# Second expert matmuls and t1 turns from split fp16 operands, with the steps in a new order

### Which function is being tuned?

```python
x = clip(batchnorm(conv3x3(sign(clip(batchnorm(conv3x3(sign(x), sign(w1))))), sign(w2)) + x))   # 32 x 128 x 28 x 28
t = tokens(x)                                    # 32 x 784 x 128
t = t + banded_additive_attention(layernorm(t))  # this sum is the kernel's t1
y = layernorm(t)
combine = top2_of_softmax(y @ router_w.T)        # 8 experts
out = y
for e in range(8):
    h = gelu(y @ w1[e] + b1[e])
    out = out + combine[:, e:e + 1] * (h @ w2[e] + b2[e])
x = from_tokens(t + out)
```

### Which lines change?

- 18 of the 64 `down` steps (experts 1, 4 and 6 of chains 2 to 7) become three fp16 passes: high weights with high product, low weights with high product, high weights with low product. A new ScalarE step `high_product` rounds the weighed tile to fp16, and a new VectorE step `low_product` subtracts it. The two halves of a tile lie in a ring of two slots.
- The weights w2 are split once, by `high_w2` on ScalarE and `low_w2` on GpSimd.
- In chains 2 to 7 `turn_t1` is made of two fp16 passes per tile, high and low part of t1 with `centre16`; the new steps `high_t1` (ScalarE) and `low_t1` (VectorE) make the parts.
- The whole list ORDER is another one. Its ends are shown.

```diff
--- before.py
+++ after.py
@@ -85,6 +85,10 @@
 POOL_ADDS = (2,5)
 SPREAD_RING = 3
 PIECES = 2
+SPLIT_T1 = (2, 3, 4, 5, 6, 7)
+SPLIT_RING = 2
+SPLIT_DOWN = ((2, 1), (2, 4), (2, 6), (3, 1), (3, 4), (3, 6), (4, 1), (4, 4), (4, 6), (5, 1), (5, 4), (5, 6), (6, 1), (6,
+              4), (6, 6), (7, 1), (7, 4), (7, 6))
 HIDDEN_RING, WEIGHED_RING = 6, 4
 BN_ACT = ((0, 1), (0, 3), (1, 0), (1, 1), (1, 2), (1, 3))
 BN_ORDER = tuple((b, j) for b in range(2) for j in range(4))
 ORDER = """
-    batch_norm 0 0, turn_windows 0 0, scale_w1 0 0, clip 0 0, turn_windows 0 1, clip 0 1, turn_windows 0 2,
-    turn_windows 0 3, queries 0 0, keys 0 0, batch_norm 0 1, batch_norm 0 2, clip 0 2, clip 0 3, batch_norm 0 3,
...
-    square_t1 1 3, down 5 4, copy_weights 1 2, down 5 5, gelu 5 4, down 5 6, up 6 4, up 6 5, gelu 5 5, gelu 5 6,
-    down 5 7, up 6 6, up 6 7, keep_weights 1 2, rest_weights 1 2, turn_weights 1 3, weigh 5 1, weigh 5 2, t1_sum
-    1 3, t1_var 1 3, down 6 0, down 6 1, down 6 2, widen 1 1, widen 1 2, weigh 5 3, weigh 5 4, t1_normalise 1 3,
-    weigh 5 5, weigh 5 6, top 1 3, up 7 0, gap 1 3, gelu 5 7, gelu 6 0, top_index 1 3, up 7 1, keep_x2 1 3,
-    t1_rstd 1 0, t1_rstd 1 1, chosen 1 3, down 6 3, gelu 6 1, high_x2 1 3, widen 1 3, gate 1 3, up 7 2, up 7 3,
-    tilt 1 3, weights 1 3, down 6 4, up 7 4, up 7 5, weigh 5 7, round_weights 1 3, weigh 6 0, down 6 5, weigh 6
-    1, rest_weights 1 3, finish 5 0, weigh 6 2, low_x2 1 3, gelu 6 2, gelu 6 3, gelu 6 4, weigh 6 3, weigh 6 4,
-    copy_weights 1 3, weigh 6 5, weigh 6 6, residual 1 3, weigh 6 7, weigh 7 0, weigh 7 1, finish 6 0, t1_rstd 1
-    2, weigh 7 2, weigh 7 3, down 6 6, weigh 7 4, down 6 7, gelu 6 5, up 7 6, gelu 6 6, keep_weights 1 3, up 7
-    7, down 7 0, down 7 1, gelu 6 7, down 7 2, down 7 3, down 7 4, gelu 7 0, gelu 7 1, gelu 7 2, gelu 7 3, down
-    7 5, down 7 6, weigh 7 5, weigh 7 6, weigh 7 7, down 7 7, finish 7 0, gelu 7 4, gelu 7 5, gelu 7 6, t1_rstd
-    1 3, gelu 7 7
+    turn_windows 0 0, scale_w2 0 0, turn_windows 0 1, batch_norm 0 0, scale_w1 0 0, clip 0 0, turn_windows 0 2,
+    batch_norm 0 1, turn_windows 0 3, batch_norm 0 2, queries 0 0, keys 0 0, batch_norm 0 3, batch_norm 1 0,
...
+    up 6 1, turn_x2 1 3, gelu 6 1, weigh 5 2, weights 1 2, round_weights 1 2, finish 4 0, t1_sum 1 3, up 6 2, up
+    6 3, logits 1 3, low_product 5 1, rest_weights 1 2, t1_var 1 3, weigh 5 3, weigh 5 4, weigh 5 5, down 5 4,
+    down 5 5, down 5 6, t1_normalise 1 3, weigh 5 6, weigh 5 7, low_product 5 4, low_product 5 6, keep_x2 1 3,
+    top 1 3, gap 1 3, top_index 1 3, chosen 1 3, up 6 4, up 6 5, turn_weights 1 3, tilt 1 3, weights 1 3, down 5
+    7, up 6 6, up 6 7, down 6 0, high_product 5 6, round_weights 1 3, gate 1 3, gelu 6 2, up 7 0, gelu 6 3, up 7
+    1, rest_weights 1 3, low_x2 1 3, weigh 6 0, copy_weights 1 3, finish 5 0, down 6 1, high_x2 1 3, weigh 6 1,
+    weigh 6 2, weigh 6 3, gelu 6 4, up 7 2, gelu 6 5, down 6 2, down 6 3, low_product 6 1, up 7 3, up 7 4,
+    keep_weights 1 3, down 6 4, weigh 6 4, gelu 6 6, weigh 6 5, weigh 6 6, high_product 6 1, low_product 6 4,
+    low_product 6 6, down 6 5, gelu 6 7, gelu 7 0, down 6 6, residual 1 3, down 6 7, t1_rstd 1 1, t1_rstd 1 2,
+    up 7 5, up 7 6, high_product 6 4, gelu 7 1, weigh 6 7, weigh 7 0, weigh 7 1, t1_rstd 1 3, gelu 7 2,
+    high_product 6 6, finish 6 0, gelu 7 3, gelu 7 4, low_product 7 1, high_product 7 1, gelu 7 5, down 7 0,
+    gelu 7 6, weigh 7 2, weigh 7 3, down 7 1, down 7 2, weigh 7 4, weigh 7 5, high_product 7 4, weigh 7 6,
+    high_product 7 6, up 7 7, low_product 7 4, low_product 7 6, down 7 3, down 7 4, down 7 5, down 7 6, gelu 7
+    7, weigh 7 7, down 7 7, finish 7 0
 """
...
@@ -196,7 +208,7 @@
 
 CONST_LOADS = 20
 
-POOL_WA, POOL_PADS, POOL_IDENT, POOL_ALL = 1, 2, 6, 20
+POOL_WA, POOL_PADS, POOL_IDENT, POOL_ALL = 1, 2, 6, 21
 
 
 def build(nc, x, w1, w2, gamma1, beta1, gamma2, beta2, Wt, Wx, bh, Wa, ba, router_w,
@@ -234,6 +246,7 @@
         ident = sb("ident", [P, P])
         ident16 = sb("ident16", [P, P], F16)
         centre = sb("centre", [P, P])
+        centre16 = sb("centre16", [P, P], F16)
         ident_bf = sb("ident_bf", [P, P], BF16)
         minus_high = sb("minus_high", [P, P], F16)
         ones = sb("ones", [P, WIN])
@@ -257,6 +270,7 @@
         b2rows = sb("b2rows", [STACK, 2])
         w1hl = sb("w1hl", [P, 2, EXPERTS, P], F16)
         w2f = sb("w2f", [P, EXPERTS, P])
+        w2hl = sb("w2hl", [P, 2, EXPERTS, P], F16)
         bnp = sb("bnp", [P, 4])
         bna = sb("bna", [P, 2, 2])
         bnv = sb("bnv", [P, 2, 5])
@@ -333,6 +347,9 @@
         spread, at = shared(arena, at, [P, SPREAD_RING, HALF * EXPERTS])
         hidden, at = shared(arena, at, [P, HIDDEN_RING, HALF])
         weighed, at = shared(arena, at, [P, WEIGHED_RING, HALF])
+        halves, at = shared(arena, at, [P, SPLIT_RING, 2 * HALF], F16)
+        t1h, at = shared(arena, at, [P, HALF], F16)
+        t1l, at = shared(arena, at, [P, HALF], F16)
         weights_d = nc.dram_tensor("token_weights", [CHAINS, EXPERTS, HALF], F32, kind="Internal").ap()
         assert at <= words_ab, (at, words_ab)
 
@@ -403,6 +420,7 @@
         s_wTok = sem("probs_t_ready")
         s_pv = sem("values_weighed")
         s_t1 = sem("t1_ready")
+        s_t1h, s_t1l = sem("t1_high_ready"), sem("t1_low_ready")
         s_t1T = sem("t1_transposed")
         s_sq2 = sem("t1_squares_ready")
         s_var2 = sem("t1_var_ready")
@@ -428,6 +446,8 @@
         s_spread = [[sem(f"token_weights_{i}_spread_{k}") for k in range(SPREAD_RING)] for i in range(PIECES)]
         s_weighed = sem("hidden_weighed")
         s_down = sem("down_done")
+        s_w2high, s_w2low = sem("expert_w2_high_ready"), sem("expert_w2_low_ready")
+        s_ph, s_pl = sem("product_high_ready"), sem("product_low_ready")
         s_fin = sem("half_finished")
 
         def img(pad):
@@ -446,6 +466,16 @@
         def sums_2(g, high):
 
             return g if high else LAST + g
+
+        def split_at(v):
+
+            k = SPLIT_DOWN.index((v // EXPERTS, v % EXPERTS))
+            return k, halves[:, k % SPLIT_RING, 0:HALF], halves[:, k % SPLIT_RING, HALF:]
+
+        def slot_before(k):
+
+            chain, expert = SPLIT_DOWN[k - SPLIT_RING]
+            return EXPERTS * chain + expert
 
         def quarters(bank, width):
             return lambda i: bank[:, i * width:(i + 1) * width]
@@ -598,6 +628,7 @@
             link(g_.tensor_scalar(minus_high[:, :], ident[:, :], -HIGH, None, ALU.mult))
             link(g_.memset(neg_half[:, :], -0.5))
             link(g_.tensor_scalar(centre[:, :], ident[:, :], 1.0 / P, None, ALU.subtract))
+            link(g_.tensor_copy(centre16[:, :], centre[:, :]))
 
             link(g_.affine_select(out=band01[:, :], in_=ones[0:TILE, :], compare_op=ALU.is_ge, fill=0.0,
                                   base=BACK - EDGE, pattern=[[1, WIN]], channel_multiplier=-1))
@@ -653,6 +684,9 @@
                 if name == "low_w1":
                     pool.wait_ge(s_w1, 2)
                     g_.tensor_tensor(w1hl[:, 1, :, :], w1f, w1hl[:, 0, :, :], ALU.subtract).then_inc(s_w1ok, 1)
+                if name == "low_w2":
+                    pool.wait_ge(s_w2high, 1)
+                    g_.tensor_tensor(w2hl[:, 1, :, :], w2f[:, :, :], w2hl[:, 0, :, :], ALU.subtract).then_inc(s_w2low, 1)
                 if name == "window_rstd":
                     pool.wait_ge(s_var[j], b + 1)
                     g_.tensor_tensor(rstd[:, n, :], lvar[j], neg_half[:, 0:HT], ALU.pow).then_inc(s_rstd[j], 1)
@@ -826,6 +860,12 @@
                         act.wait_ge(s_pv, n)
                     a_.activation(wideT.rearrange("p i t -> p (i t)"), first_bank(n)[:, 0:HT * TILE],
                                   ACT.Copy).then_inc(s_wTok, 1)
+                if name == "high_t1":
+                    k = SPLIT_T1.index(n)
+                    act.wait_ge(s_t1, n + 1)
+                    if k > 0:
+                        act.wait_ge(s_t1T, SPLIT_T1[k - 1] + 1)
+                    a_.activation(t1h, half_of(j, b), ACT.Copy).then_inc(s_t1h, 1)
                 if name == "square_t1":
                     act.wait_ge(s_t1T, n + 1)
                     if n > 0:
@@ -859,6 +899,16 @@
                         act.wait_ge(s_down, EXPERTS * (n - 2) + 1)
                     a_.activation(cTh[:, n % 2, :], first_bank(n)[0:STACK, 0:HALF], ACT.Copy).then_inc(s_cTh, 1)
 
+                if name == "high_w2":
+                    act.wait_ge(s_w2ok, 1)
+                    a_.activation(w2hl[:, 0, :, :], w2f[:, :, :], ACT.Copy).then_inc(s_w2high, 1)
+                if name == "high_product":
+                    v = EXPERTS * b + j
+                    k, high, low = split_at(v)
+                    act.wait_ge(s_weighed, v + 1)
+                    if k >= SPLIT_RING:
+                        act.wait_ge(s_down, slot_before(k) + 1)
+                    a_.activation(high, weighed[:, v % WEIGHED_RING, :], ACT.Copy).then_inc(s_ph, 1)
```

(120 more changed lines are left out.)

### What does the profiler show before the change?

How to read it: one execution, slowest core, us unless ns; L and a number is a source line. 1 busy time by engine, 2 the same in 40 slices (tenths; PEclk the granted TensorE clock), 3 DMA queues, 4 the chain that set the end, 5 groups by cost and what they waited for, 6 DMA issues and landing times.

```text
span 293.4 us, 4967 instructions; the slowest of 8 cores (288.3 to 293.4 us)
## 1 busy us (share of the span) xinstructions
PE 266.4 (91%) x1653; PEld 157.2 (54%) x1653; DVE 230.9 (79%) x573; ACT 201.2 (69%) x371; POOL 54.0 (18%) x70
## 2 busy tenths in 40 slices
PE   6499999998999999987856987999999899999976
PEld 3255555564555555546611645467676566766543
DVE  1458999998799999868999989699689377675633
ACT  1149899993579999996898499958656345555630
POOL 8200000005000000003577452410530021010000
PEclk9999999999999999999979999999999999999999
DMA  6999999100000000000000000425062415525180
GB/s 165 300 325 319 325 317 297 22 2 0 0 0 4 0 0 2 0 0 4 1 2 0 0 2 0 146 80 219 4 247 81 170 29 219 168 83 206 47 275 27
DMA packets 11786, 30.00 MB, mean 102 GB/s; under 512 B 2184, under 2 KB 5360, under 8 KB 11760
## 3 DMA queue, kind: packets, MB, share of 16 engines
q1 hardware_dynamic: 11760, 29.69, 30.8%
HBM read 27.98 MB, written 1.71 MB: 101 GB/s over the span
## 4 chain that ended last, share of the span: by engine, by line
PE 60%; DVE 12%; DMA 9%; ACT 8%; issue 6%; POOL 4%; DVEq 0%; SPq 0%; ACTq 0%; POOLq 0%
PE psX L1451 11%; PE psA L1261 9%; PE psF L1261 6%; PE psW L1261 6%; PE psX L1261 6%; DMA arena<-token_weights 4%; ACT arena L811 3%; DMA arena<-in_x_dram 3%; DMA token_weights<-arena 2%; POOL arena L495 2%; ACT arena L708 2%; PE psF L1360 2%; PE psW L1402 2%; PE psA L1395 2%; PE psA L1436 1%
## 5 line engine op out<-in xcount | busy, mean ns | idle before, releaser
L1451 PE MATMUL psX<-arena,w2f 128*128 128x392 f32 x128 | 48.2, 500 | 0.0
L708 ACT ACTIVATE arena<-arena 128x784 bf16<-128x784 f32 (+1 forms) x52 | 44.1, 847 | 0.4
L1215 DVE TENSOR_TENSOR arena<-arena 128x392 f32<-128x392 f32 x64 | 34.5, 567 | 9.9 <-DMA arena<-token_weights 6.8
L1261 PE MATMUL psA<-arena 128*128 128x392 f16 x144 | 28.4, 355 | 5.5 <-DVE arena L909 5.5
L1451 PEld LDWEIGHTS psX<-arena,w2f 128*128 128x128 f32 x128 | 22.7, 190 | 11.7 <-issue 1.4
L704 ACT ACTIVATE arena<-arena 128x784 f16<-128x784 f32 (+1 forms) x34 | 27.5, 810 | 0.4
L867 ACT ACTIVATE arena<-psX,rwT 128x392 f32<-128x392 f32 x32 | 18.7, 585 | 11.6 <-PE psX L1438 11.6
L867 ACT ACTIVATE arena<-psA,rwT 128x392 f32<-128x392 f32 x32 | 18.7, 583 | 11.1 <-PE psA L1438 7.1
L811 ACT ACTIVATE arena<-arena,bh 128x1568 f32<-128x1568 f32 x16 | 24.8, 1594 | 1.8 <-DVE arena L495 1.5
L1261 PE MATMUL psX<-arena 128*128 128x392 f16 x144 | 25.8, 333 | 0.1
L1261 PE MATMUL psF<-arena 128*128 128x392 f16 x144 | 25.8, 332 | 0.0
(11 more groups left out here) (203 smaller groups left out, 548.9 us busy)
## 6 DMA issues: line engine op xcount, KB each, us to landing
arena<-in_x_dram SPq DMA_DIRECT2D x16, 784.0 KB, 19.4
arena<-token_weights SPq DMA_DIRECT2D x16, 784.0 KB, 6.8
out_dram<-arena SPq DMA_DIRECT2D x8, 196.0 KB, 7.3
arena<-in_L_conv_w_dram SPq DMA_DIRECT2D x2, 576.0 KB, 12.8
w1f<-in_L_ffn_w_dram SPq DMA_DIRECT2D x1, 512.0 KB, 16.9
w2f<-in_L_ffn_w_dram SPq DMA_DIRECT2D x1, 512.0 KB, 16.6
token_weights<-arena SPq DMA_DIRECT2D x8, 12.2 KB
bh<-in_L_attn_bh_dram SPq DMA_DIRECT2D x4, 0.1 KB
```

What stands on the lines that cost most here:

```text
L708: return a_.activation(squares, v, ACT.Square, accum_out=sums[:, 1, n:n + 1])
L1215: v_.tensor_tensor(weighed[:, v % WEIGHED_RING, :], hidden[:, v % HIDDEN_RING, :], spread[:, b % SPREAD_RING, j * HALF:(j + 1) * HALF], AL ...
L1261: ins = mm(dst[:, b, 0:HALF], cw[:, c, k * P:(k + 1) * P], pad[:, b * ROWS + k // 3:b * ROWS + k // 3 + ROWS, k % 3:k % 3 + SIDE], start=( ...
L1451: mm(acc[:, 0:HALF], w2f[:, j, :], weighed[:, v % WEIGHED_RING, :], start=False, stop=(j == EXPERTS - 1)).then_inc(s_down, 1)
```

### How fast was the old version?

| | |
|---|---|
| time, median of 3 runs | 294.61 us (293.26 to 295.49) |
| the profiled execution's own time | 295.13 us |
| its span in the trace (slowest core) | 293.4 us |
| cores | 288.3 to 293.4 us |
| busy, TensorE matmul (PE) | 266.4 us, 91% |
| busy, VectorE (DVE) | 230.9 us, 79% |
| busy, ScalarE (ACT) | 201.2 us, 69% |
| busy, GpSimd (POOL) | 54.0 us, 18% |
| share of PE in the chain of work that ended last | 60% |

### What was predicted before the run?

The prediction took TensorE to bound the kernel from about 190 us. It summed 294.6 - 5.5 (cheaper matmuls) + 2 (added work) - 1 (new order) = 290.1 us, range 285.5 to 295.5 us.

### Did it help?

Change in run time: -1.4%.

The kernel after takes 290.35 us (median of 20 runs, 289.22 to 294.51), the kernel before 294.57 us (median of 20 runs beside it). The ratio is 0.9861 with a 95% interval of 0.9842 to 0.9881: 4.1 us less. Executions in which the cores of one die were disturbed are left out of all ratios and means here.

What follows compares the result with a forecast made beforehand.

Steps and rivals of the forecast that it cites:

- 5.5 us off: On TensorE, nearly all in stretches where it is full: cheaper down matmuls and turns of t1 together save 5.5 us.
- 2 us back: Added roundings (ScalarE) and subtractions (VectorE), around 175 to 200 us and in the last chain, cost 2 us.
- 1 us off for the order: Last chain's routing starts a little earlier and the opening is packed anew: 1 us gained, uncertain in both directions.
- TensorE bounds the second half: From about 190 us TensorE bounds the kernel: busy 20.0 of 20 us from 250 to 270 us.
- 18 downs save 2.9 us: On TensorE, three fp16 passes (0.50 us) replace one fp32 down (0.66 us): 0.16 us less, 18 times, 2.9 us.
- Six turns save 2.6 us: On TensorE, two fp16 passes take about half of an fp32 turn's 0.87 us: 0.43 us less, 2.6 us in six.
- The way to slower: VectorE and ScalarE hold up gelu and weigh, TensorE waits: about 301 us; chance of over 1% slower 0.16.

### Why was the prediction right?

The kernel after took 4.1 us less than the one before, and the main cause is the shorter TensorE time of the split matmuls. With the kernel after kept in every step and only its matmuls put back to fp32, the kernel took 296.3 us, 1.0062 of the time before, against 0.9861: 5.9 us (give or take 1.3), for 5.4 us of TensorE's busy time. The prediction was 290.1 us and the kernel took 290.35. The terms were 5.5 us off, 2 us back and 1 us off for the order; measured, they are 5.5 us off, 1.4 us back (give or take 1.3) and nothing for the order (give or take 1.1). The errors of the last two terms have opposite signs, and that the sum came within 0.3 us is luck; the mechanism and the size of its main term are not.

- **TensorE bounds the second half, and there its savings reach the end.** Right. From 250 to 270 us it was busy 20.0 of 20 us before and after, and of the 5.1 us by which the splits shortened TensorE's work in the new order (mean of the cores) all lay after 190 us. The Trainium skill, "FP8 and Floating Point Precision", section "TensorE Precision Notes", says that true fp32 takes four passes through the array. The trace agrees: an fp32 down took 0.66 us, four times the 0.165 us from one fp16 pass to the next, and three passes took 0.49 us.
- **18 downs save 2.9 us.** Right in TensorE time (18 times 0.165 us is 3.0 us; the busy time fell by 2.7 us). With the downs alone split, in the new order, the kernel took 292.03 us, ratio 0.992 against 1.0001 for that order with no split: 2.4 us arrived (give or take 1.4).
- **Six turns save 2.6 us.** The estimate of half held: 0.87 us became 0.45, so 2.5 us. With the turns alone split the kernel took 293.16 us, ratio 0.9949 (0.9917 to 0.9981): 1.5 us arrived, give or take 1.5, so whether a part was lost is open.
- **The added work gives back 2 us, and does so in the last chain.** The place and the reason were wrong. The size is not far off: what didn't arrive is 1.4 us on the slowest core (5.5 us of TensorE time, 4.1 us of gain over the new order alone, give or take 1.3), though in the mean of the cores only 0.5 us (5.1 and 4.6 us). In the last 15.5 us before the last matmul TensorE was busy 15.45 us; the products and subtractions of the last chain didn't hold it up. With the cheap passes on constant tiles, without the rounding and subtraction of t1 and of the products, the kernel took 290.74 us, ratio 0.9860, the same as with them within 1.9 us. Where the added work was run with the fp32 matmuls it cost 1.8 us (0.0061, give or take 1.6), so it isn't shown to be free everywhere. Which gaps of TensorE take what didn't arrive is open.
- **The new order gains 1 us.** This step failed. With the new order and no split the kernel took 294.83 us, ratio 1.0001 (0.9963 to 1.0038). A gain of 1 us (0.9966) is at the very edge of that interval, but the mean core was 1.2 us slower (291.7 against 290.5 us): TensorE stood still 1.6 us less from 124 to 150 us, but 3.6 us more from 150 to 190 us. What the order does is to make room for the added steps. With both splits put into the old order, the new steps at places taken from the new one, the kernel took 324.81 us, ratio 1.1031; VectorE waited 18.4 us for roundings on ScalarE, where it waited 0.7 us in the kernel after. That was one placement; how much a better one in the old order would save is not known.
- **The way to slower, two more engines that hold up gelu and weigh.** It didn't happen in the new order, and it is what the run with the splits in the old order showed, at 324.81 us beyond the 301 us forecast for it: the mechanism is real, and the places of the new steps decide whether it is paid.
